# Diffusion accumulator kept in SBUF from the stage before, table copy moved to an earlier stage

## What was changed

The accumulator, the attended values and the gathered rows of the first layer now share one SBUF buffer (`edge_rows`) that lives through `diffuse`. `mlp` writes each tile of `h` into it and stores it from there. `diffuse` loads only partition 1 of it (one row of each tile, 100 rows of 1 KB), since those rows are set in DRAM at the end of `mlp`. The copy of the sources' half of `h` to `h2`, before in 4 pieces at the start of `diffuse`, stands in 16 pieces in the queries stage, one behind every fifth tile. Weights of the middle stages stay allocated to the end.

```diff
+        sb = lambda name, shape, dt=F32: first_ctx.enter_context(nc.sbuf_tensor(name, shape, dt))
+        self.bc.update({n: sb(f"{n}_bc", [P, D]) for n in self.bc_names[3:]})
+        self.w1x = sb("w1x", [P, C, D + 4 * H])
+        self.w1s = sb("w1s", [P, C, D + 3 * H])
...
-    NX, AHEAD = 6, 4
+    NX, COPIES = 6, 16
...
         def _(sp):
             for k, name in enumerate(("bq", "bv", "bk")):
                 sp.dma_start(bias[:, k, :], net.a[name].partition_broadcast(P)).then_inc(bias_in, 16)
+            part = net.R // COPIES
+            for c in range(COPIES):
+                sp.wait_ge(keyed, (c + 1) * (T // (COPIES + 1)))
+                rows = slice(net.R + c * part, net.R + (c + 1) * part)
+                sp.dma_start(net.h2[rows, :], net.h[rows, :]).then_inc(copied, 16)
+            sp.wait_ge(copied, 16 * COPIES)
...
-        HH = st.sb("g_h", [P, G, D], n=2)
+        HH = st.sb("g_h_bound", [T, 1, D])
...
+
+        def h_rows(k):
+            return net.acc[:, k * G:(k + 1) * G, :] if k < N else HH[:]
...
-                    sp.dma_start(tiles(net.h, k), HH[k % 2][:]).then_inc(h_out[k % 2], 16)
+                    sp.dma_start(tiles(net.h, k), h_rows(k)).then_inc(h_out[k % 2], 16)
...
-            put(net.h, net.bound_row, HH[N % 2])
...
+            put(net.h, net.bound_row, HH)
...
                     act.wait_ge(rows_biased, k + 1)
-                    past(act, h_out[k % 2], 16 * (k // 2))
                     real = net.real if k < N else net.ones
-                    nc.scalar.activation(HH[k % 2][0:p, 0:w, :], HB[0:p, 0:w, :], ACT.Silu, scale=real[0:p, 0:1]).then_inc(h_ready, 1)
+                    nc.scalar.activation(h_rows(k), HB[0:p, 0:w, :], ACT.Silu, scale=real[0:p, 0:1]).then_inc(h_ready, 1)
...
-        acc = st.sb("i_acc", [P, T, D])
+        acc = net.acc
...
                     gp.wait_ge(scattered, 16 * s)
-                if s == 1:
-                    gp.wait_ge(copied, 64)
                 gather(net, M[q % NM][:], tabs[s % 2], net.table_row[:, t:t + 1]).then_inc(got[q % NM], 16)
...
         def _(act):
-            for c in range(T // CHUNK):
-                act.dma_start(acc[:, c * CHUNK:(c + 1) * CHUNK, :],
-                              net.h[c * CHUNK * P:(c + 1) * CHUNK * P, :].rearrange("(t p) d -> p t d", p=P)).then_inc(acc_in[c], 16)
-            for c in range(4):
-                rows = slice(R + c * (R // 4), R + (c + 1) * (R // 4))
-                act.dma_start(net.h2[rows, :], net.h[rows, :]).then_inc(copied, 16)
+            act.dma_start(acc[1:2, :, :], net.h[0:R, :].rearrange("(t p) d -> p t d", p=P)[1:2, :, :]).then_inc(first_in, 16)
             for i in range(TURNS):
...
                 else:
-                    if s == 0 and t % CHUNK == 0:
-                        dve.wait_ge(acc_in[t // CHUNK], 16)
+                    if q == 0:
+                        dve.wait_ge(first_in, 16)
...
-        with ExitStack() as edge_ctx:
-            net = Net(nc, a, ctx, edge_ctx)
+        with ExitStack() as first_ctx:
+            net = Net(nc, a, ctx, first_ctx)
...
                     gat1(net)
-            with nc.sbuf_tensor("scores_2", [P, 2, net.T], F32) as net.scores, nc.sbuf_tensor("out1_src", [P, net.T, net.D], F32) as net.out1_src:
+        with nc.sbuf_tensor("edge_rows", [P, net.T, net.D], F32) as edge_rows:
+            net.out1_src = net.v_edge = net.acc = edge_rows
+            with nc.sbuf_tensor("scores_2", [P, 2, net.T], F32) as net.scores:
                 gather_out1(net)
                 gat2(net)
-            with nc.sbuf_tensor("scores_3", [P, net.H, net.T], F32) as net.scores, nc.sbuf_tensor("v_edge", [P, net.T, net.D], F32) as net.v_edge:
+            with nc.sbuf_tensor("scores_3", [P, net.H, net.T], F32) as net.scores:
                 project_qkv(net)
                 softmax(net, 3)
                 attend(net)
             mlp(net)
-        tab = diffuse(net)
+            tab = diffuse(net)
```

More of the change, by code:

```diff
@@ L91, with __init__ @@
 class Net:
-    def __init__(self, nc, a, ctx, edge_ctx):
+    def __init__(self, nc, a, ctx, first_ctx):
         self.nc, self.a = nc, a
@@ L135, in __init__ @@
         self.real = sb("real", [P, 1])
[L137 to L140, removed]
         self.w2 = sb("w2", [P, C, D])
@@ L2065, in project_qkv @@
         got = st.sem("e_gathered", NX)
+        copied = st.sem("e_h_copied")
         bias_in, tp_made, xt_ready, queried, keyed, q_ready, v_ready, k_ready, qk_ready, scored = (st.sem(f"e_{n}") for n in (
@@ L2433, in _ @@
                 gp.wait_ge(h_out[u], 16 * (N // 2))
-            put(net.h, net.bound_row, HH[N % 2])
+            put(net.h, net.bound_row, HH)
             gp.wait_ge(scattered, 32)
-            put(net.h, net.first_row, HH[N % 2])
+            put(net.h, net.first_row, HH)
             gp.wait_ge(scattered, 48)
@@ L2694, in diffuse @@
     tabs = [net.h, net.h2]
-    NM, NY, AHEAD, CHUNK = 10, 10, 8, 10
+    NM, NY, AHEAD = 10, 10, 8
     with Stage(nc) as st:
@@ L2706, in diffuse @@
         scale = st.sb("i_scale", [P, STEPS, T])
[L2707 to L2710, removed]
+        got, eq_in, stored = st.sem("i_gathered", NM), st.sem("i_eq_loaded", NM), st.sem("i_stored", NY)
+        first_in, scale_ready, summed, added, ends_in, scattered = (
+            st.sem(f"i_{n}") for n in ("first_rows_loaded", "scale_ready", "summed", "added", "ends_loaded", "scattered"))
+        assert T % NM == 0 and T % NY == 0
         TURNS = dn.units + 5
```

## What the kernel has to compute

```python
x = _layernorm(x + _L0_gnn_ref(...))   # two graph attention layers
x = _layernorm(x + _L1_gnn_ref(...))   # queries, keys, values, softmax per destination
x = _layernorm(x + _L2_gnn_ref(...))   # gated MLP on edges, summed per destination
x = _layernorm(x + _L3_gnn_ref(...))   # below

def _L3_gnn_ref(h, src, dst, W_in, b_in, W_out, b_out):
    h = silu(h @ W_in.T + b_in)
    deg = segment_sum(ones, dst); inv_deg = 1.0 / clip(deg, 1.0)
    out = term = h
    for i in range(1, 7):
        term = segment_sum(term[src], dst) * inv_deg[:, None] / float(i)
        out = out + term
    return out @ W_out.T + b_out
```

## Baseline

| | us |
|---|---|
| median of 3 executions | 3917.52 |
| the three executions | 3924.81, 3917.52, 3917.25 |
| span of the profiled execution | 3924.5 |
| PE busy in the span | 3261.1 (83%) |
| DVE busy | 2815.4 (72%) |
| POOL busy | 2087.1 (53%) |
| ACT busy | 1882.4 (48%) |

### Its profile

How to read it: one execution, slowest core, us unless ns; L and a number is a source line. 1 busy time by engine, 2 the same in 40 slices (tenths; PEclk the granted TensorE clock), 3 DMA queues, 4 the chain that set the end, 5 groups by cost and what they waited for, 6 DMA issues and landing times. The chain is left out here.

```text
span 3924.5 us, 56642 instructions
## 1 busy us (share of the span) xinstructions
PE 3261.1 (83%) x14868; PEld 2626.7 (67%) x14868; DVE 2815.4 (72%) x7890; ACT 1882.4 (48%) x5403; POOL 2087.1 (53%) x2120
## 2 busy tenths in 40 slices
PE   5999927688576899477999993599999999999865
PEld 4888715476454566245777772587878787888754
DVE  5676768698587466794666662598989898989733
ACT  3777705466333121142333331366666666666555
POOL 4767500475365666033333322476767676767667
PEclk8999958899799999657999996799999999999998
DMA  5788739443375333183333335886868686878765
GB/s 145 244 244 247 235 95 354 153 134 108 107 211 174 94 88 87 54 247 99 111 116 115 111 110 187 283 252 199 251 201 252 197 251 201 253 208 242 209 210 164
DMA packets 690467, 710.71 MB, mean 181 GB/s; under 512 B 73444, under 2 KB 644190, under 8 KB 689796
## 3 DMA queue, kind: packets, MB, share of 16 engines
q1 hardware_dynamic: 592204, 484.13, 39.8%
q0 software_dynamic: 68288, 181.26, 17.1%
q10 hardware_dynamic: 29660, 41.70, 3.2%
HBM read 427.77 MB, written 296.22 MB: 184 GB/s over the span
## 5 line engine op out<-in xcount | busy, mean ns | idle before, releaser
L616 POOL DMA_INDIRECT s_i_messages<-h,table_row x600 | 614.0, 1023 | 190.4 <-issue 158.3
L2801 PE MATMUL s_i_bank<-s_i_messages,s_i_equal 128*128 128x256 f32 x1200 | 362.5, 386 | 74.3 <-issue 36.6
L926 POOL TENSOR_TENSOR n_powers<-n_powers,neg_half 128x8 f32<-128x8 f32 (+3 forms) x164 | 268.5, 1637 | 229.9 <-DVE n_powers L891 149.4
L851 ACT ACTIVATE n_z<-gamma_bc,n_powers 128x256 f32<-128x256 f32 x320 | 174.8, 593 | 356.5 <-POOL n_powers L926 356.5
L810 PE MATMUL s_n_bank<-w,n_xt 128*128 128x256 f32 x1280 | 306.9, 383 | 22.6 <-DMA n_xt<-in_x_t 22.6
L828 PE MATMUL s_n_bank<-w_out,n_ht 128*128 128x256 f32 x1280 | 311.7, 387 | 5.6 <-ACT n_ht L838 5.3
L2838 DVE SCALAR_TENSOR_TENSOR s_i_y<-s_i_bank,s_i_scale,s_i_acc 128x256 f32<-128x256 f32 x600 | 285.2, 476 | 34.3 <-PE s_i_bank L2801 32.2
L819 PE MATMUL s_n_bank<-n_x3t,w_in 128*128 128x256 f32 x1280 | 303.2, 380 | 0.0
L2801 PEld LDWEIGHTS s_i_bank<-s_i_messages,s_i_equal 128*128 128x128 f32 x1200 | 219.3, 193 | 101.1 <-issue 42.2
L810 PEld LDWEIGHTS s_n_bank<-w,n_xt 128*128 128x128 f32 x1280 | 246.0, 192 | 58.0 <-DMA n_xt<-in_x_t 23.8
L828 PEld LDWEIGHTS s_n_bank<-w_out,n_ht 128*128 128x128 f32 x1280 | 247.3, 195 | 46.2 <-ACT n_ht L838 11.9
(11 more groups left out here) (444 smaller groups left out, 9169.7 us busy)
## 6 DMA issues: line engine op xcount, KB each, us to landing
h<-s_i_y SPq DMA_DIRECT2D x600, 128.0 KB, 3.9
n_xt<-in_x_t SPq DMA_DIRECT2D x160, 256.0 KB
out<-n_w SPq DMA_DIRECT2D x160, 256.0 KB
s_i_equal<-eq_tab SPq DMA_DIRECT2D x600, 64.0 KB
x<-s_x_rows SPq DMA_DIRECT2D x100, 256.0 KB
out<-s_a_hs SPq DMA_DIRECT2D x100, 128.0 KB
proj_dst<-s_a_hd SPq DMA_DIRECT2D x100, 128.0 KB
h<-s_h_rows SPq DMA_DIRECT2D x50, 256.0 KB, 4.1
```

Of the source, the lines that this page charges most:

```text
L616: return net.nc.gpsimd.indirect_dma_start(out, None, table, bass.IndirectOffsetOnAxis(index, 0))
L851: sc = self.nc.scalar.activation(self.Z[u][:, g, :], self.net.bc["gamma"][:], ACT.Identity, bias=v[:, 8 + g:9 + g], scale=v[:, 10 + g:11 + g])
L926: self.nc.gpsimd.tensor_tensor(v[:, 8 + b0:8 + b1], v[:, b0:b1], self.net.neg_half[:, 0:b1 - b0], ALU.pow).then_inc(self.powered, 1)
L2801: nc.tensor.matmul(banks[r % 4][:, 0:D], EQ[q % NM][:], M[q % NM][:], start=True, stop=True).then_inc(summed, 1)
```

## Expected

The prediction took the diffusion's start as DMA-bound and the rest as TensorE-bound: 3917.5 - 72 (earlier start) + 5 (pipeline filling) + 2 (moved copy) = 3852, shaded to 3850 us, range 3838 to 3868 with 8 chances in 10.

## Timing with the edit

New time over old: 0.9819, so faster.

The changed kernel takes 3848.68 us (median of 4, 3847.02 to 3850.12); the kernel before took 3918.65 us beside it. That is 70.0 us less, a ratio of 0.9819 (95% interval 0.9805 to 0.9833). The forecast was 3850 us.

The account below looks back on a forecast made before the run.

Parts of the forecast that it names:

- the shift would reach the end whole: Diffusion: the third dense product starts 72 us earlier, and all that follows is TensorE-bound and in order, so nothing is lost.
- the copy would cost about 2 us in the queries stage: Queries stage, TensorE-bound at DMA share 0.34: the moved copy adds about 87 GB/s over some 300 us, costing 2 us.
- The other outcome that the prediction named: Queries stage: 16 copies each block gathers for a quarter of 30.7 us, 123 us in all, giving 3974 us; slower: 0.03.
- The count of the turns: Diffusion's start: dense products at 2411.06, 2419.71 and 2499.92 us taken as first, second and third, so two turns before steady flow.
- the same rule: Diffusion's start: the second turn takes 8.7 us like the first, so the third product starts at about 2428 us.
- the same sum: Whole kernel: 3917.5 - 72 + 5 + 2 = 3852 us, shaded to 3850.
- The allowance of 5 us for a pipeline that fills: Diffusion's start: a pipeline filling with waits of its own, at a low clock, may keep some 5 us of the gain.
- The mechanism: Diffusion's start, DMA-bound: edge masks, gathers and dense rows queue behind 25,600 KB of loads and copies; removing both gains 72 us.

## Looking back

### Why the prediction was right, and which step failed

**The main cause.** Before, the diffusion began with 25,600 KB of transfers in one burst, ten loads of the accumulator and a copy of half a table. Until they were through, TensorE had two gaps of 32.29 and 36.57 us, and between 2450 and 2500 us it worked 7.49 us. The first gap came from ScalarE, which issued the transfers itself and was held for 46.5 us; the second from a mask of 64 KB that SyncE issued just behind the copy and that landed 42 us later, with the copy's last piece. The change takes the burst away. Counted from the stage's first issue, TensorE reaches the fourth dense product 72.1 us earlier (21.2 us in place of 93.3), and the stage is 71.7 us shorter. With only the copy put back at that place the kernel lost 34.9 us again (40.3 in the stage); with only the ten loads put back, 26.0 us (26.9 in the stage).

**That the shift would reach the end whole** held: 72.1 us at the fourth product, 71.7 us at the start of the output stage. The rest of the stage is the same work in the same fixed order, with TensorE busy 50.00 of 50 us once the flow was steady.

**That the copy would cost about 2 us in the queries stage** was close, and a little too much: the stage takes 298.6 us from the first to the last move of its tiles without the copy, 297.6 us with it. TensorE bounds that stage as well, but the DMA share was 0.34 in a window of the kernel before; with the copy it is 0.42 from 1290 to 1590 us in place of 0.29 without (128 in place of 85 GB/s, half of the 87 GB/s that the prediction added), and 16 pieces of 800 KB landed in 5.0 us each. The other outcome that the prediction named, in which each piece blocks the gathers and the time rises to 3974 us, did not come about.

**The count of the turns was wrong.** The prediction called the dense product at 2499.92 us the third of the stage. It is the fourth; the third stands at 2457.44 us, between the two gaps. Two turns of 8.7 us gave 2428 us and a gain of 72 us. With the right count the same rule would have given 2411 + 26 = 2437 us and 63 us, and a forecast of 3861.5 us by the same sum. It came out since the turns were also shorter than assumed: 5.8, 3.5 and 6.1 us without the burst, 15.4 us in all against the 17.4 us that were laid down for two. Two errors of opposite sign cancelled, so the closeness of the 72 us is luck.

**The allowance of 5 us for a pipeline that fills** is not found behind that product (0.4 us from 72.1 to 71.7); what the filling costs lies inside the three turns.

**The mechanism was half of it.** The prediction had masks, gathers and dense rows stand in the queues behind the burst. That is how the second gap came: the mask that TensorE needed was issued at 2455.05 us in 0.43 us and landed at 2497.4 us. It is also how the copy alone costs its 34.9 us: put back by itself, it made the masks of the first two tiles land 27.8 and 46.0 us after their issue, and TensorE stood for both. The first gap, which the prediction did not explain, ended another way. ScalarE issued the ten loads itself, which took it 40.78 us, and its first squares came at 2453.10 us. With ScalarE held for 37.5 us by 72 activations and no bytes at all, TensorE, VectorE and GpSimd stopped as well, and the stage lost 23.1 us, against 26.9 us with the ten loads put back.

Freeing ScalarE was not enough where the pieces were made long for it. With the same bytes in pieces of 10 KB the ten issues took 6.74 us, the squares came at 2413.79 us, and the kernel took 3877.10 us, against 3878.99 us with pieces of 1 KB. TensorE then waited for its first four masks, which landed 20.9 to 29.7 us after their issue; beside the short pieces the first eight landed after 7.7 to 10.2 us. One wait had been exchanged for another.

The Trainium skill's page "DMA: Bandwidth & Descriptors", section "Issuing engines are not separate DMA queues", says that transfers started by different engines run on the same 16 DMA engines and interleave. This case's traces agree: with the copy issued by ScalarE, a mask of SyncE landed after 46.0 us in place of 6.8 us. The same section calls the issue time saved by using several engines usually small against the transfer; here one burst of many small pieces held the engine that issued it for 40.78 us, about as long as 13.1 MB take to move at the 346 GB/s measured between 2450 and 2500 us (an estimate of 38 us), so for such a burst the measurement decides otherwise.

**What stays open.** In the stage the two halves add up to 67.2 us of 71.7; in medians to 60.9 us of 70.0, or to 69.5 us if both are taken straight from the changed kernel's median. What the remainder is was not split further. That the copy costs more than the loads at equal bytes (40.3 against 26.9 us in the stage) goes with the size of its DMA packets: 51,200 bytes in the trace, against 1,024 and 10,240 in the loads in short and long pieces, and masks landed the later the larger they were. No run altered the packets of the copy alone. Short pieces issued by an engine that nothing stands behind, and loads spread thinly over the diffusion's first step, were not tried.

### What to carry to other kernels

Bytes that a stage needs only later are cheapest in an earlier stage whose DMA queues have room, in pieces spread over its turns: the same 12,800 KB cost 35 us or more as a burst and nothing as 16 pieces at a DMA share of 0.34. At a stage's start look at two things. One is how long the issues themselves take: ten loads held ScalarE for 40 us, and everything behind them in its program with it. The other is when the small transfers land that the stage needs first: a mask issued in under 1 us landed 46 us later, behind bytes that nobody waited for. Before mending one of the two waits, ask what it does to the other: here longer pieces freed ScalarE, the masks landed later for it, and not a microsecond over 2 came back.

### What the runs showed of the hardware

- The time to issue 13.1 MB depends on the pieces: 40.40 us for ten loads in pieces of 1 KB, 6.74 us in pieces of 10 KB, 2.50 us for the same amount as four copies between tables in DRAM.
- A transfer issued quickly can still land late, and the size of the packets in front of it counts. By the updates of its semaphore, SyncE's first mask of 64 KB landed 7.4 us after its issue in the changed kernel, 7.7 us beside loads in packets of 1,024 bytes, 20.9 us beside the same bytes in packets of 10,240, and 27.8 us beside the copy in packets of 51,200.
- The issues are slowed too: beside the burst in short pieces SyncE's first eight masks were issued in 4.47 us, beside the one in long pieces in 11.09 us (first and second fence).

```profile
2404.38 4.47 SPq L2737 DMA_DIRECT2D s_i_equal<-eq_tab  x8
```

```profile
2401.05 11.09 SPq L2737 DMA_DIRECT2D s_i_equal<-eq_tab  x8
```

- TensorE's granted clock after an idle stretch differs from one execution to the next. It was 0.50, the lower of its two levels (1.2 of 2.4 GHz), while TensorE idled ahead of the `mlp` stage (0.00 us busy from 1795 to 1805 us, then 5.72 of 10 us, kernel before). A little later it was 0.59 in one 10 us window of the kernel before and 1.00 in the same window, counted from the stage's first products, of the changed one:

```profile
1815.00:1825.00 10.00, 10.00 (x29) 7.22 (x28) 0.04 (x1) 1.44 (x3) 0.00 (x0) 0.59 0.03 8
```

```profile
1811.00:1821.00 10.00, 10.00 (x45) 7.53 (x45) 1.99 (x3) 2.87 (x6) 0.00 (x0) 1.00 0.03 8
```

The first ran 29 products in its 10 us, the second 45. In the four kernels with a part put back the same window shows 0.62 to 0.69. From the first product of `mlp` to the start of the diffusion these four took 593.8 to 594.3 us, the changed kernel 592.2 us, though all five run the same `mlp` code. The diffusion's start lay between 2399.6 and 2404.9 us in these five profiles, so the 7.0 us between before and after at that place cannot be credited to the change.
